# Third layer's chunk stage: two heads per product from zero-padded factors, sequences staggered by two levels

**Trace summary.** How to read it: one execution, slowest core, us unless ns; L and a number is a source line. 1 busy time by engine, 2 the same in 40 slices (tenths; PEclk the granted TensorE clock), 3 DMA queues, 4 the chain that set the end, 5 groups by cost and what they waited for, 6 DMA issues and landing times. The chain is left out here.

```text
span 4685.9 us, 104503 instructions
## 1 busy us (share of the span) xinstructions
PE 3549.5 (76%) x36276; PEld 2140.7 (46%) x36276; DVE 2637.0 (56%) x5965; ACT 1923.7 (41%) x3727; POOL 1148.1 (24%) x1770
## 2 busy tenths in 40 slices
PE   4699999569965999735999625374447459999997
PEld 1244444347742222223777511064447336666665
DVE  5567777521134777556777656804443556666664
ACT  3366666323333677611333213121003235665662
POOL 0011111000000111103777514300002524444441
PEclk9799999769986899957999855585558669999999
DMA  3322222000002211004665300020000323333330
GB/s 93 79 55 57 57 57 57 16 10 10 10 0 67 47 42 46 21 4 110 160 157 158 94 30 33 14 83 8 4 4 2 75 73 116 115 113 118 118 113 27
DMA packets 197380, 287.23 MB, mean 61 GB/s; under 512 B 40449, under 2 KB 154440, under 8 KB 196690
## 3 DMA queue, kind: packets, MB, share of 16 engines
q1 hardware_dynamic: 192982, 274.74, 20.9%
q0 software_dynamic: 4096, 8.40, 1.0%
HBM read 229.01 MB, written 35.72 MB: 56 GB/s over the span
## 5 line engine op out<-in xcount | busy, mean ns | idle before, releaser
L716 DVE TENSOR_REDUCE att_mx<-att_pS 128x1 f32<-128x512 f32 (+4 forms) x960 | 730.5, 787 | 292.3 <-PE att_pS L587 186.5
L679 ACT ACTIVATE att_E<-att_pX,att_gs 128x512 f32<-128x512 f32 (+3 forms) x1024 | 722.9, 740 | 412.6 <-PE att_pX L613 176.7
L582 PE MATMUL att_pS<-att_ks,att_qs 72*128 72x512 bf16 (+4 forms) x1536 | 410.7, 340 | 79.0 <-DMA att_ks<-parts 55.7
L1863 POOL TENSOR_TENSOR att_E<-att_E,att_rz 128x128 f32<-128x128 f32 (+3 forms) x512 | 357.5, 719 | 436.2 <-DVE att_rz L2071 436.2
L607 PE MATMUL att_pX<-att_qs,att_ks 75*128 75x512 bf16 (+4 forms) x1536 | 422.6, 330 | 30.9 <-ACT att_E L679 15.4
L1573 POOL TENSOR_TENSOR pairs_h<-pairs_m,pairs_r 128x512 f32<-128x512 f32 x272 | 345.9, 1272 | 353.9 <-DVE pairs_m L1636 343.7
L1597 PEld LDWEIGHTS pairs_po<-pairs_a,pairs_h 128*128 128x128 f32 x2176 | 286.7, 193 | 130.9 <-issue 128.5
L624 PE MATMUL att_pO<-att_E,att_vs 128*9 128x512 f32 (+3 forms) x3072 | 322.2, 491 | 1.3 <-ACT att_E L679 1.3
L545 POOL CAST att_mp<-att_m 16x128 bf16<-16x128 f32 x288 | 80.5, 279 | 944.9 <-DVE att_m L727 919.6
L1618 ACT ACTIVATE pairs_r<-pairs_ph 128x512 f32<-128x512 f32 x272 | 162.5, 597 | 332.4 <-PE pairs_ph L1589 331.2
L2002 ACT ACTIVATE att_E<-att_S,att_nm 128x128 f32<-128x128 f32 (+3 forms) x512 | 282.1, 556 | 39.5 <-DVE att_nm L2065 39.4
(11 more groups left out here) (407 smaller groups left out, 6468.2 us busy)
## 6 DMA issues: line engine op xcount, KB each, us to landing
pairs_c<-weights SPq DMA_DIRECT2D x272, 256.0 KB, 3.9
att_bias<-in_bias_dram SPq DMA_DIRECT2D x64, 896.0 KB, 4.5
parts<-proj_part SPq DMA_DIRECT2D x144, 128.0 KB, 2.3
att_xb<-xnT SPq DMA_DIRECT2D x64, 256.0 KB, 2.7
att_qs<-parts SPq DMA_DIRECT2D x192, 64.0 KB
att_ks<-parts SPq DMA_DIRECT2D x192, 64.0 KB
att_w<-in_w3a_dram SPq DMA_DIRECT2D x64, 192.0 KB, 2.4
att_qs<-parts SPq DMA_DIRECT2D x96, 96.0 KB
```

The costliest lines, as they stand in the source:

```text
L582: ins = nc.tensor.matmul(pS[:, bank, n * w:(n + 1) * w], qs[:K1, u, x, q * P:(q + 1) * P], ks[:K1, u, x, :w], start=(n == 0 or not causal) ...
L679: nc.scalar.activation(E[:, kt % 2, WIDE * xp:WIDE * (xp + 1), :w], places(c)[0], ACT.Exp, scale=gs[:, g % 2, gain_of:gain_of + 1]).then_i ...
L716: V.reduce_max(dst, src, AX.X).then_inc(s_mx, 1)
L1863: nc.gpsimd.tensor_tensor(E[:, k, :width(j)], E[:, k, :width(j)], rz[:, u, k:k + 1].broadcast_to([P, width(j)]), ALU.mult).then_inc(s_n, 1)
```

**Starting point.**

- time, median of 3: 4673.77 us
- profiled execution: own time, span: 4687.77 us, 4685.9 us
- busy over the whole span: PE 76%, DVE 56%, ACT 41%, POOL 24%
- third layer's chunk stage: from about 3167 to 3525 us of the span
- 3255 to 3346 us, one pair of sequences: busy: PE 42.50, DVE 39.75, ACT 9.01, POOL 0.00 us
- granted TensorE clock in that stretch: 0.52 of full speed

**Task.**

```python
def _step(S, inp):
    q_t, k_t, v_t, g_t, b_t = inp
    S = S * jnp.exp(g_t)[..., None, None]
    v_eff = (v_t - jnp.einsum('bhk,bhkv->bhv', k_t, S)) * b_t[..., None]
    S = S + k_t[..., None] * v_eff[..., None, :]
    o_t = jnp.einsum('bhk,bhkv->bhv', q_t, S)
    return (S, o_t)
```

**Patch.** A product now takes two heads per matmul. The left factor is laid out as 64 columns for each chunk, where one half is zero for either head of a pair (a block diagonal), so that a matmul is 64x64 by 64x32 and 32 of them make a product instead of 64. The scores k k^T and q k^T become one product with 64 columns at the right. ScalarE writes the padded factors with two activations each, scaled with columns of zeros and ones (`own`). GpSimd masks L for each level straight into the padded layout, and multiplies q and k by the decays. Each sequence starts two levels behind the one before it, so that at every step two sequences are at different levels, while the scores or the transpositions of a coming one are taken between the pK and the pQ products. The loop is written out.

```diff
-        def blocks(dst, lhs, rhs):
+        def blocks(dst, lhs, rhs, n=C):
             for c in range(NC2):
-                for h in range(H2):
-                    rows, cols = slice(h * 32, h * 32 + 32), slice(c * C, (c + 1) * C)
-                    ins = nc.tensor.matmul(dst[rows, cols], lhs[rows, cols], rhs[rows, cols], start=True, stop=True)
+                for h in range(2):
+                    rows = slice(h * HP, (h + 1) * HP)
+                    ins = nc.tensor.matmul(dst[rows, c * n:(c + 1) * n], lhs[rows, c].rearrange("p a i -> p (a i)"), rhs[rows, c * n:(c + 1) * n], start=True, stop=True)
             return ins
...
+        def running(t):
+            return [(g, t - 2 * g) for g in (t // 2 - 1, t // 2) if 0 <= g < B]
...
             @block.tensor
...
+                def scores(g):
+                    pe.wait_ge(s_kq, g + 1)
+                    if g:
+                        pe.wait_ge(s_at, g)
+                    pe.nop(nofuse=True)
+                    blocks(flat(pKQ[:, :, :, :]), kbd, flat(kq[:, :, :, :]), 2 * C).then_inc(s_KQ, 1)
...
+                for t in range(FIRST, LAST):
+                    for g, l in running(t):
+                        corner(g, l)
+                    if t % 2 == 0 and t // 2 + 1 < B and t >= -2:
+                        scores(t // 2 + 1)
+                    if t % 2 and (t + 3) // 2 < B and t >= -3:
+                        turn((t + 3) // 2)
+                    for g, l in running(t):
+                        product(g, l)
...
             @block.scalar
...
+                def halved(dst, src):
+                    for a in range(2):
+                        ins = nc.scalar.activation(dst[:, :, a], c3(src), ACT.Copy, scale=own[:, a:a + 1])
+                    return ins
+
+                def corner(g, l):
+                    v = g % 2
+                    act.wait_ge(s_Y[v], nth(g, l))
+                    if nth(g, l) > 1:
+                        act.wait_ge(s_Z[v], nth(g, l) - 1)
+                    halved(Y[:, v], pK[:, v]).then_inc(s_Yc[v], 1)
...
+            @block.gpsimd
+            def _(pool):
...
+                def masked(g, l):
...
+                    nc.gpsimd.tensor_tensor(Lm[:, v, l % 2], Lb, mb, ALU.mult).then_inc(s_Lm[v], 1)
...
+                def decayed(g):
...
+                    nc.gpsimd.tensor_tensor(seq(q, g), seq(q, g), G[:, :], ALU.mult)
+                    nc.gpsimd.tensor_tensor(seq(k, g), seq(k, g), G[:, :], ALU.mult).then_inc(s_G, 1)
...
             @block.vector
...
+                for t in range(FIRST, LAST):
+                    if t % 2 == 0:
+                        if t // 2 + 2 < B:
+                            repeat(t // 2 + 2)
+                        if 0 <= t // 2 + 1 < B:
+                            scans(t // 2 + 1)
+                    elif 0 <= (t + 1) // 2 < B:
+                        lower((t + 1) // 2)
+                    for g, l in running(t):
+                        join(g, l)
```

More of the change, by code:

```diff
@@ L2357, in _, with chunks_phase @@
                 run_bodies(dve, B, body)
-def chunks_phase(nc, R, name, ab, q, k, kd, inv, at_, last_g, tiles):
+def chunks_phase(nc, R, name, ab, q, k, kd, inv, at_, last_g, tiles, halves):
     LV = (2, 4, 8, 16)
+    NL = len(LV)
+    HP = P // 2
+    FIRST, LAST = -2 * NL // 2, 2 * (B - 1) + NL
     with phase(nc, name) as p:
         cs = p.sb("cs", [P, 8, C])
+        bd = p.sb("bd", [P, NL, 2, C])
+        own = p.sb("own", [P, 2])
         eye = p.sb("eye", [P, T])
-        rep = p.sb("rep", [P, 2, 2, QT, P])
+        rep = p.sb("rep", [P, 2, QT, P])
@@ L2368, in chunks_phase @@
         brow = p.sb("brow", [P, 2, T])
-        arow = p.sb("arow", [P, 2, T])
         a1 = p.sb("a1", [P, T])
         a0 = p.sb("a0", [P, T])
-        M = p.sb("M", [P, 2, T])
+        M = p.sb("M", [P, T])
         G = p.sb("G", [P, T])
-        ks = p.sb("ks", [P, 2, T])
-        qs = p.sb("qs", [P, 2, T])
-        kt = p.sb("kt", [P, T])
+        kq = p.sb("kq", [P, NC2, 2, C])
+        kbd = p.sb("kbd", [P, NC2, 2, C])
+        bc = p.sb("bc", [P, 2, T])
         L = p.sb("L", [P, 2, T])
-        Lm = p.sb("Lm", [P, 2, 2, T])
+        Lm = p.sb("Lm", [P, 2, 2, NC2, 2, C])
@@ L2379, in chunks_phase @@
         X = p.sb("X", [P, 2, T])
-        Xt = p.sb("Xt", [P, 2, T])
-        Y = p.sb("Y", [P, 2, T])
-        bc = p.sb("bc", [P, 2, T])
+        Xt = p.sb("Xt", [P, 3, T])
+        Y = p.sb("Y", [P, 2, NC2, 2, C])
         pR = p.ps("pR", [P, 2, T])
+        pKQ = p.ps("pKQ", [P, NC2, 2, C])
         pK = p.ps("pK", [P, 2, T])
         pQ = p.ps("pQ", [P, 2, T])
-        s_c, s_rep, s_row, s_rc, s_kq, s_T, s_Y, s_Yc, s_Z, s_end = (p.sem(n) for n in ("c", "rep", "row", "rc", "kq", "T", "Y", "Yc", "Z", "end"))
+        s_c, s_zero, s_rep, s_row, s_ev, s_kq, s_KQ, s_scan, s_kt, s_L, s_at, s_bc, s_base, s_G, s_end = (
+            p.sem(n) for n in ("c", "zero", "rep", "row", "ev", "kq", "KQ", "scan", "kt", "L", "at", "bc", "base", "G", "end"))
@@ L2387, in chunks_phase, with nth @@
+        s_T, s_Lm, s_Y, s_Yc, s_Z = ([p.sem(f"{n}{v}") for v in range(2)] for n in ("T", "Lm", "Y", "Yc", "Z"))
         c3 = lambda a: a.rearrange("p (c i) -> p c i", i=C)
         cst = lambda n: cs[:, n].rearrange("p (o i) -> p o i", o=1).broadcast_to([P, NC2, C])
-        NL = len(LV)
-        NBODY = B // 2
-        def blocks(dst, lhs, rhs):
+        seq = lambda a, g: a[:, g * T:(g + 1) * T]
+        def nth(g, l):
+            return g // 2 * NL + l + 1
+        def running(t):
+            return [(g, t - 2 * g) for g in (t // 2 - 1, t // 2) if 0 <= g < B]
@@ L2403, in _ @@
                 sp.dma_start(cs[:, :, :], tiles).then_inc(s_c, 16)
+                sp.dma_start(bd[:, :, :, :].rearrange("p l a i -> p (l a i)"), halves[:, 2:]).then_inc(s_c, 16)
+                sp.dma_start(own[:, :], halves[:, :2]).then_inc(s_c, 16)
             @block.tensor
             def _(pe):
[L2407 to L2432, removed]
@@ L2434, in _ @@
-                run_bodies(pe, NBODY, body)
+                flat = lambda a: a.rearrange("p c a i -> p (c a i)")
+                def corner(g, l):
+                    v = g % 2
+                    pe.wait_ge(s_T[v], nth(g, l))
+                    pe.wait_ge(s_Lm[v], nth(g, l))
+                    if nth(g, l) > 1:
+                        pe.wait_ge(s_Yc[v], nth(g, l) - 1)
+                    pe.nop(nofuse=True)
+                    blocks(pK[:, v], Lm[:, v, l % 2], X[:, v]).then_inc(s_Y[v], 1)
@@ new lines, in product @@
+                def product(g, l):
+                    v = g % 2
+                    pe.wait_ge(s_Yc[v], nth(g, l))
+                    if l == 0 and g >= 2:
+                        pe.wait_ge(s_end, g - 1)
+                    pe.nop(nofuse=True)
+                    blocks(pQ[:, v], Y[:, v], Xt[:, g % 3]).then_inc(s_Z[v], 1)
+                def scores(g):
+                    pe.wait_ge(s_kq, g + 1)
+                    if g:
+                        pe.wait_ge(s_at, g)
+                    pe.nop(nofuse=True)
+                    blocks(flat(pKQ[:, :, :, :]), kbd, flat(kq[:, :, :, :]), 2 * C).then_inc(s_KQ, 1)
@@ new lines, in turn @@
+                def turn(g):
+                    pe.wait_ge(s_rep, g + 1)
+                    if g:
+                        pe.wait_ge(s_ev, g)
+                    for m in range(2):
+                        for j in range(QT):
+                            ins = nc.tensor.transpose(pR[:, m, j * P:(j + 1) * P], rep[:, m, j], R.ident[:, :])
+                    ins.then_inc(s_row, 1)
+                for t in range(FIRST, LAST):
[7 more added lines that the diff above has]
+                        product(g, l)
@@ L2436, in _ @@
             @block.scalar
             def _(act):
[L2438 to L2453, removed]
@@ L2455, in _, with corner @@
-                run_bodies(act, NBODY, body)
+                act.wait_ge(s_c, 48)
+                act.wait_ge(s_zero, 1)
+                def halved(dst, src):
+                    for a in range(2):
+                        ins = nc.scalar.activation(dst[:, :, a], c3(src), ACT.Copy, scale=own[:, a:a + 1])
+                    return ins
+                def corner(g, l):
+                    v = g % 2
+                    act.wait_ge(s_Y[v], nth(g, l))
+                    if nth(g, l) > 1:
+                        act.wait_ge(s_Z[v], nth(g, l) - 1)
+                    halved(Y[:, v], pK[:, v]).then_inc(s_Yc[v], 1)
@@ new lines, in copies, with leave @@
+                def copies(g):
+                    if g:
+                        act.wait_ge(s_KQ, g)
+                    nc.scalar.activation(kq[:, :, 0], c3(seq(k, g)), ACT.Copy)
+                    nc.scalar.activation(kq[:, :, 1], c3(seq(q, g)), ACT.Copy)
+                    halved(kbd, seq(k, g)).then_inc(s_kq, 1)
+                def leave(g):
+                    act.wait_ge(s_row, g + 1)
+                    if g:
+                        act.wait_ge(s_scan, g)
+                    if g >= 2:
```

(110 more changed lines are left out.)

**Outcome.** New time over old: 0.9742, so faster.

The kernel takes 4552.09 us after the change (4550.7 to 4555.05) against 4673.74 us before (medians of 4 runs each): ratio 0.9742, 95% interval 0.9725 to 0.9758, or 121.65 us less. The profiled execution has a span of 4550.0 us.

What follows compares the result with a forecast made beforehand. TensorE's instruction stream was taken to bound the chunk stage. Seven pairs of steps at 23.5 us, 15 to fill, 18 and 15 at the ends: about 213 against 358, 145 less, 5 given back; 4534 us, range 4500 to 4590.

Steps and rivals of the forecast that it cites:

- the small matmuls were bound by the stream of their instructions: Chunk stage before the change: 64 matmuls cost about 3.9 us however short, 1.95 us of burst then 2.1 us idle.
- a padded product takes 2.05 us in every stretch: Chunk stage, eight level products per sequence: 32 matmuls each, about 30 ns per record, counted as 8 x 2.05 us.
- The filling of the pipeline: Start of the chunk stage: 15 us to fill the pipeline.
- The ends, where one sequence runs alone: Steps at both ends of the chunk stage, with one sequence alone: 18 and 15 us.
- The steady periods: Middle of the chunk stage: 23.5 us for each of seven full pairs of steps.
- The 5 us given back for stalls: Taken off the 145 us saving for stalls between engines, above all VectorE waiting for GpSimd's mask every other step.
- VectorE at 15 us per sequence: Chunk stage: VectorE keeps four additions, three transpositions, lower, scans and the rest, about 15 us per sequence.
- GpSimd at 11.4 us: Chunk stage, per sequence: four masks of 1,024 columns at about 2.1 us and three of 512 at 1.04.
- moving the masks and the decays to GpSimd is worth something on the path: Chunk stage: GpSimd's masks counted at 11.4 us per sequence, VectorE's remaining work about 15 us, both below TensorE's 22.3.

**Why the prediction was nearly right, and what it had wrong.**

The forecast was 4534 us (4500 to 4590), faster, from 140 us saved; measured were 4552.09 us and 121.65 us saved.

The main cause of the gain is a pair of levers in the chunk stage that need each other. The stage took, in us:

| | old order | sequences staggered, next one prepared meanwhile |
|---|---|---|
| one head per matmul | 358.1 | 293.2 |
| two heads per matmul | 335.7 | 235.2 |

Two heads at once save 22.4 us alone, the new order 64.9 us alone, both together 122.9 us, which is 35.6 us more than the sum. (The corners are not quite clean: two heads in the old order left the scores at one head per matmul, and the new order with one head kept the scores of k and q in one product.) Before, TensorE's instructions came in 16 KB packets about every 4 us, each enough for some 125 recorded matmuls, about 62 real ones, which were done in 2 us. The new order with small matmuls runs into that supply: 73 packets in 293.2 us. The padded matmuls need 37 packets. But at the clock of 1.2 GHz a padded product takes 3.5 us, hardly less than the 3.9 us for which the supply held a product of one head. It takes 1.95 us only at 2.4 GHz.

So the second half of the gain hangs on the clock. Keeping TensorE busy is not what raised it: with two heads in the old order it worked for 47.90 us without a gap at 0.50, and in the kernel after the change it did so for 27.40 us in the seventh period. In the six steady periods (a period is two steps of the pipeline, in which one sequence starts) the clock rose each time within the product of the scores of the coming sequence, which the new order puts between the levels. What in it does this, its 64 columns or the mix of work, was not isolated. As an estimate from these rows, a steady period at the low clock throughout would be eight products at 3.5 us, scores at 3.7, transpositions at 2.0 and the gap of 1.7, in which TensorE waits for VectorE's X, or about 35 us: no less than the 33.3 us of the new order with one head.

Point by point:

- That the small matmuls were bound by the stream of their instructions, 3.9 us per product, and not by the array: right. With the products of one head put back in the new order the stage took 293.2 us, and gaps of 2 us "issue" stayed between bursts of 127 records.
- That a padded product takes 2.05 us in every stretch: this is the step that failed. The term was taken from 64-column records of 32x32 tiles in another stage (64 in 1.93 us, at a clock of 0.50) and used for every stretch. Measured are 1.95 us at the full clock and 3.5 us at half of it. Width was not the measure: at the full clock 64 records of 64 columns took 2.06 us and 64 of 32 columns 1.95 us, and at half the clock 3.68 and 3.6 us. The weight loads fill the same time (3.52 of 3.62 us), so they are the likely bound at the low clock; that was not isolated. At the full clock 128 records take 3.9 us, which is also the pace at which the packets came before, so there the supply may be the limit.
- The filling of the pipeline, 15 us expected, took 19.5 us (3154.97 to 3174.50), with VectorE's addition blocked for 2.8 us by GpSimd at its end.
- The ends, where one sequence runs alone: the first two steps took 21.5 us against 18, the last two 20.6 us against 15. There the clock is 0.50 for the most part (0.58 and 0.50 as means of the two stretches), and most products take 3.6 us.
- The steady periods, 23.5 us expected, took 24.1 us, six of them 144.4 us. That this term came out was luck, by compensation: six products at 1.95 us instead of 2.05, transpositions in 1.1 us instead of 2, scores in 3.3 us instead of 3.9, but two products in 7.04 us and a gap of 1.7 us that the forecast did not have. The seventh, at the low clock throughout, took 29.2 us. In all 235.2 us against the 213 us forecast. The 5 us given back for stalls cover a quarter of the difference, and that the total still lay within 4500 to 4590 us owes to the width of that range, not to a right account of the clock.
- The low clock began at the gap in five of the six steady periods and ahead of the seventh. With 16 idle transpositions in the gap the products behind it took 3.92 us instead of 7.04, but in three of the six periods the clock then fell at the gap of the next step, and the six together took 150.2 us instead of 144.4. The stage took 222.0 us instead of 235.2 because the full clock now held in the seventh period (16.95 us instead of 29.2) and for part of the first and last steps.
- VectorE at 15 us per sequence: too low. It was busy 19.7 us, about 5 us of it in operations that stood still while a GpSimd operation ran; the rest is what was expected. GpSimd at 11.4 us was too low as well, it was busy 14.0 us (112.34 in the stage, for eight sequences), a mask taking 2.46 us instead of 2.1. The addition of the identity (`eye`) took 2.83 us beside a mask of GpSimd and 0.69 us with the masks on VectorE. The Trainium skill, "SBUF — State Buffer", section "Who interferes with whom", says that a VectorE instruction with two inputs in SBUF contends with a GpSimd instruction that reads SBUF. The same page of the Trainium skill, section "Summary: rules for kernel authors", says that the second one to issue is blocked until the first finishes. By that rule the addition, started 0.07 us after a mask of 2.36 us, would end up to 0.69 us behind it, and the trace agrees: it ended 0.55 us behind.
- That moving the masks and the decays to GpSimd is worth something on the path: it brought nothing that was measured. With all of it back on VectorE the kernel took 4548.85 us (ratio 0.9722, interval 0.9706 to 0.9738) and the stage 232.0 us.

**What to carry to other kernels.**

When many small matmuls leave idle "issue" time between bursts of equal length, count the instruction packets of the stretch: if they come at an even pace from end to end, a better order alone soon meets the same limit. Fewer and larger matmuls lift it, but alone they may bring little while the clock is low (here 64.9 us from the order alone, 22.4 from two heads alone, 122.9 from both). Price a matmul at both levels of the clock and decide for each stretch, the ends of a pipeline too, which one will be granted. Do not take a busy TensorE for one at the full clock: look in a trace which work the rises coincide with. Before work is moved from VectorE to GpSimd, look which VectorE operations will stand beside it: here the stalls cost as much as the move saved.

**What was not expected of the hardware.**

- In the steady periods after the change a gap of 1.7 us on TensorE, though TensorE was busy for over 22 of each 24 us, was followed each time by products at half the clock (128 records in 7.04 us). Useless transpositions in that gap made the kernel faster, stage 222.0 us instead of 235.2, though not where they were meant to: the steady periods lost 5.8 us and the ends gained 19.0.
- With two heads per matmul in the old order TensorE was busy for 47.90 us without a gap, and the clock stayed at 0.50 throughout.
- A copy of 16 columns on VectorE took 1.24 us beside a GpSimd multiplication, 0.17 us without one.
- A padded matmul of 64x64 costs the same with 32 and with 64 columns at the right (1.95 and 2.06 us per 64 records), so by these numbers the scores of k and q in one product cost about half of what they would in two (an estimate; padded scores in two products were not run).
